# A one-core language-model tower: all four engine queues reordered, and five of the eighteen block sums moved from GpSimd to VectorE

### What does this kernel compute?

```python
h = token_W[x] * (x != 0) + pe[j - pad_num]          # scan over the first axis: skips after a separator
# attention over n with a relative bias, one head of width 64
q, k, v = split(layernorm(layernorm(h)) @ qkv_w + qkv_b)
attn = softmax(q @ k.T + bias_table[m - n + N - 1]) * scale
h = h + layernorm((attn @ v) @ proj_w + proj_b)
# experts: top 2 of 8, hidden width 128
x = layernorm(h)
w = softmax(top2(x @ Wg + bg + bias))
h = h + sum_e w[e] * (relu(x @ W1[e] + b1[e]) @ W2[e] + b2[e])
```

### What was edited?

Only the order lists, one function and three waits change. `gather(n)` on VectorE, one reduction over the eight experts, is used for blocks 7, 9, 11, 13, 15 and 17 instead of 17 alone; GpSimd's `gather`, three additions, keeps 0 to 6, 8, 10, 12, 14 and 16. VectorE's waits for the gather before it. `skip_values` waits for `s_vh`, since it now comes ahead of `value_parts`, and `skip_scores` for the second `s_h2`. SyncE's queue is as it was. The numbers of the functions' steps are unchanged.

```diff
@@ gpsimd
             def skip_values():
+                pool.wait_ge(s_vh, 1)
                 link(parts(vh_skip[:], lambda i: vs_part[:, i], vs_rest[:]))
...
-            table_values(); value_parts(); rsqrt1(0); skip_values(); rsqrt2(0); rsqrt1(1); skip_mix(); rsqrt2(1)
+            table_values(); skip_values(); value_parts(); rsqrt1(0); bias_parts(); rsqrt2(0); rsqrt1(1); skip_mix()
...
@@ vector
             def gather(n):
                 u, i = unit_of(n)
                 dve.wait_ge(s_prod, n + 1)
+                if n:
+                    dve.wait_ge(s_gather, n)
                 ins = dve.tensor_reduce(acc[:, i, :], prod[:, n % 2].rearrange("p e d -> p d e"), AX.X, ALU.add)
...
+            weigh(9); gather(9); weigh(10); choose_b(4); early_one_hots(); weigh(11); weigh(12); gather(11); weigh(13)
+            gather(13); weigh(14); read_look(0); weigh(15); gather(15); weigh(16); read_look(1); weigh(17)
+            read_look(2); gather(17)
@@ tensor
             def skip_scores():
                 pe_.wait_ge(s_egs, 1)
                 pe_.wait_ge(s_skrow, 1)
+                pe_.wait_ge(s_h2, 2)
...
-            first_layer(4, 4); look_up(0); first_layer(4, 5); second_layer(13); look_up(1); first_layer(4, 6); look_up(2)
-            first_layer(4, 7); take_high(EXPERTS * UNITS - 1); second_layer(14); second_layer(15); second_layer(16)
-            second_layer(17)
+            first_layer(4, 6); first_layer(4, 7); second_layer(13); take_high(EXPERTS * UNITS - 1); look_up(0)
+            second_layer(14); second_layer(15); second_layer(16); look_up(1); second_layer(17); look_up(2)
```

More of the change, by code:

```diff
@@ L973, in skip_key_rows @@
                 dve.tensor_copy(sk_pT[:], bank4h[0:SKK, 2 * SKT:2 * SKT + P]).then_inc(s_skTsb, 1)
-            one_hot_rows(0, NQ); spread_values(); skip_masks(); late_one_hots(); one_hot_rows(JBLK, 2 * JBLK)
-            one_hot_rows(NQ, JBLK); skip_blocks(); toeplitz_low(0); penalties(); flat_weights(); skip_columns()
-            values(); row_maxima(); toeplitz_low(1); split_exps(); w1_low(); minus_ident(); key_part(0); rows_a(0); part_low(0)
-            rows_b(0); rows_b2(0); rows_a(1); rows_c(0); rows_b(1); rows_b2(1); key_part(1); rows_c(1); gate_bias(); choose_a(0)
@@ L985, in _ @@
-            weigh(15); weigh(16); weigh(17); gather(17)
+            spread_values(); one_hot_rows(0, NQ); one_hot_rows(JBLK, 2 * JBLK); one_hot_rows(NQ, JBLK); skip_blocks()
+            late_one_hots(); toeplitz_low(0); toeplitz_low(1); penalties(); skip_columns(); row_maxima(); skip_masks()
+            minus_ident(); values(); split_exps(); flat_weights(); w1_low(); gate_bias(); key_part(0); rows_a(0)
+            part_low(0); rows_b(0); rows_b2(0); rows_a(1); rows_c(0); rows_b(1); rows_b2(1); key_part(1); rows_c(1)
@@ L1289, in look_up @@
                 ins.then_inc(s_look, 1)
-            pair_scores(); counts(); project_values(); pair_penalties(); weights(0); turn_exps(); scores(0)
-            attend(0, 2); embed(0); weights(1); attend(2, 4); embed(1); turn(0); scores(1); gate(0)
-            first_layer(0, 0); weights(2, 0, 1); first_layer(0, 1); skip_weights(); skip_scores(); first_layer(0, 2)
-            weights(2, 1, 3); first_layer(0, 3); scores(2); weights(2, 3, 4); first_layer(0, 4); scores(3); turn(1)
-            weights(2, 4, 5); gate(1); first_layer(0, 5); weights(2, 5, 8); skip_turn(); first_layer(0, 6); weights(3, 0, 1); first_layer(0, 7)
@@ L1308, in _ @@
-            first_layer(4, 7); take_high(EXPERTS * UNITS - 1); second_layer(14); second_layer(15); second_layer(16)
-            second_layer(17)
+            counts(); pair_scores(); pair_penalties(); project_values(); turn_exps(); scores(0); weights(0)
+            attend(0, 2); scores(1); weights(2, 0, 1); embed(0); attend(2, 4); weights(2, 1, 3); weights(2, 3, 4)
+            scores(2); weights(2, 4, 5); embed(1); turn(0); weights(1); gate(0); first_layer(0, 0); skip_weights()
+            first_layer(0, 1); weights(2, 5, 8); first_layer(0, 2); scores(3); first_layer(0, 3); skip_scores()
@@ new lines, in _ @@
+            first_layer(0, 4); weights(3, 0, 1); first_layer(0, 5); weights(3, 1, 3); first_layer(0, 6); turn(1)
+            skip_turn(); weights(3, 3, 5); first_layer(0, 7); attend(6, 4); first_layer(1, 0); weights(3, 5, 8)
+            first_layer(1, 1); gate(1); first_layer(1, 2); embed(2); first_layer(1, 3); embed(3); first_layer(1, 4)
+            attend(10, 4); first_layer(1, 5); second_layer(0); first_layer(1, 6); turn(2); first_layer(1, 7)
+            second_layer(1); first_layer(2, 0); attend(14, 4); first_layer(2, 1); gate(2); first_layer(2, 2)
```

57 lines of the change are left out of this document (26 added, 31 removed).

### What did one profiled run look like?

One profiled execution on the slowest core, in us unless ns is written; L12 is line 12 of the kernel. 1 busy time (PEld: TensorE's weight loads), 2 busy tenths in 40 slices (PEclk: granted clock), 3 DMA queues, 4 the chain that ended last, 5 costly groups with the idle time before them and its releaser, 6 DMA issues.

```text
span 124.9 us, 2801 instructions
## 1 busy us (share of the span) xinstructions
PE 93.4 (75%) x1001; PEld 52.5 (42%) x1001; DVE 75.6 (61%) x319; ACT 67.9 (54%) x134; POOL 61.8 (49%) x120
## 2 busy tenths in 40 slices
PE   0659998537999599969786997608997892995920
PEld 0315955312843365537333652205543360652710
DVE  6789789989940076999599629168241503720462
ACT  1697954313424769864848689107469884427000
POOL 3065069778584004360971565724458170681580
PEclk9999999965556999999999999995599999999995
DMA  1990000000000000000000000010000100004301
GB/s 34 260 387 20 0 0 0 5 0 0 3 0 4 5 0 0 3 0 5 0 0 5 0 0 5 0 42 0 0 0 9 41 0 0 5 0 110 105 0 42
DMA packets 5917, 3.41 MB, mean 27 GB/s; under 512 B 4911, under 2 KB 5264, under 8 KB 5904
## 3 DMA queue, kind: packets, MB, share of 16 engines
q1 hardware_dynamic: 5394, 2.93, 8.0%
q10 hardware_dynamic: 510, 0.31, 1.1%
HBM read 2.17 MB, written 1.06 MB: 26 GB/s over the span
## 4 chain that ended last, share of the span: by engine, by line
PE 32%; DVE 30%; ACT 12%; POOL 12%; issue 8%; DMA 3%; ACTq 1%; DVEq 0%; POOLq 0%
PE bank L1234 5%; PE bank L1261 4%; ACT hid_lo L654 4%; POOL half L522 4%; PE bank L1064 3%; DVE prod L941 3%; POOL rs L496 3%; DMA qkv_sb<-in_qkv_dram 3%; DVE pT L860 3%; PE bank L1258 2%; PE bank L1243 2%; ACT hid_hi L647 2%; POOL half L523 2%; PE bank L1084 2%; PE bank L1270 2%
## 5 line engine op out<-in xcount | busy, mean ns | idle before, releaser
L647 ACT ACTIVATE hid_hi<-bank,b_down 128x512 f16<-128x512 f32 (+1 forms) x40 | 26.0, 650 | 21.1 <-PE bank L1234 21.0
L654 ACT ACTIVATE hid_lo<-bank,b_col 128x512 f16<-128x512 f32 (+1 forms) x40 | 25.9, 649 | 0.0
L522 POOL TENSOR_TENSOR half<-prod 128x256 f32<-128x256 f32 x17 | 12.3, 726 | 27.3 <-DVE prod L941 23.5
L1243 PE MATMUL bank<-hid_hi,minus_h 128*128 128x512 f16 (+1 forms) x40 | 15.3, 384 | 6.7 <-ACT hid_hi L647 6.4
L941 DVE TENSOR_TENSOR prod<-bank,comb 128x512 f32<-128x512 f32 x18 | 12.2, 689 | 12.2 <-PE bank L1264 10.1
L1234 PE MATMUL bank<-xT,w_hi 128*128 128x512 f16 (+1 forms) x40 | 15.4, 385 | 1.3 <-ACT a_sb L625 0.7
L1234 PE MATMUL bank<-xT,w_lo 128*128 128x512 f16 (+1 forms) x40 | 15.1, 379 | 0.0
L1261 PE MATMUL bank<-w_hi,hid_hi 128*128 128x64 f16 x144 | 11.7, 199 | 0.0
L1261 PE MATMUL bank<-w_lo,hid_hi 128*128 128x64 f16 x144 | 11.6, 198 | 0.0
L1261 PEld LDWEIGHTS bank<-w_hi,hid_hi 128*128 128x128 f16 x144 | 9.5, 101 | 4.5 <-issue 4.5
L1243 PEld LDWEIGHTS bank<-hid_hi,minus_h 128*128 128x128 f16 x40 | 4.1, 102 | 16.0 <-ACT hid_hi L647 13.3
(11 more groups left out here) (243 smaller groups left out, 205.0 us busy)
## 6 DMA issues: line engine op xcount, KB each, us to landing
w_sb<-in_w1g_dram SPq DMA_DIRECT2D x1, 516.0 KB, 4.1
hankel<-in_bias_table_dram SPq DMA_DIRECT2D x1, 512.0 KB, 4.4
ids_all<-ids_scratch SPq DMA_DIRECT2D x1, 512.0 KB, 4.3
out_dram<-looked SPq DMA_DIRECT2D x2, 256.0 KB
out_dram<-fin_all SPq DMA_DIRECT2D x3, 128.0 KB
w_sb<-in_w2b_dram SPq DMA_DIRECT2D x1, 260.0 KB, 4.2
vec<-in_vecs_dram ACTq DMA_DIRECT2D x1, 104.5 KB, 4.1
vec<-in_vecs_dram ACTq DMA_DIRECT2D x1, 96.0 KB, 3.1
```

The costliest lines, as they stand in the source:

```text
L522: link(pool.tensor_tensor(half[:], prod[:, n % 2, 0:4], prod[:, n % 2, 4:8], ALU.add))
L647: act.activation(hid_hi[:, k % 2, e, 0:m], bank[n % LBANKS][:, 0:m], ACT.Relu, bias=b1_down[:, e:e + 1], scale=KEEP * HSCALE / (XSCALE * X ...
L654: act.activation(hid_lo[:, k % 2, e, 0:m], bank[n % LBANKS][:, 0:m], ACT.Relu, bias=b1_col[:, e:e + 1], scale=HSCALE / (XSCALE * XSCALE)). ...
L1243: mm(bank[n % LBANKS][:, 0:m], minus_h[:], hid_hi[:, k % 2, e, 0:m], start=False, stop=True, skip_group_check=True).then_inc(s_rest, 1)
```

### What were the times without the change?

| | us |
|---|---|
| median of 3 runs (lowest 126.0, highest 129.31) | 126.74 |
| the profiled execution | 126.71 |
| its span, first to last instruction | 124.9 |
| TensorE busy | 93.4 |
| VectorE busy | 75.6 |
| ScalarE busy | 67.9 |
| GpSimd busy | 61.8 |

### What was predicted before the run?

No engine was full; work waiting in queues behind other work made the time. 25.75 + 17.5 + 26.0 + 11.9 + 12.3 + 10.5 = 104.0, plus 2.35 last store and 1.8 from span to run: 108 us, own range 104 to 111.

### Faster or slower?

Change in run time: -17.5%.

The changed kernel takes 105.81 us in the median of four runs (104.3 to 107.25), the kernel before 126.79 beside it. Two of the four runs took 107.2 at a mean granted clock of 0.96 instead of 0.98, and the ratio leaves such runs out: 0.825 of the time, 95% interval 0.818 to 0.832. The profiled execution took 104.45 us, its span is 102.7, so times of stages are compared with 104.45.

What follows compares the result with a forecast made beforehand.

Steps and rivals of the forecast that it cites:

- Front: Start to first row scaling, 23.65 us before: 2.1 us slower, 25.75, with bounds +1.0 and +3.5.
- Stage 1: First row scaling to unit 1's first large hid_hi: 24.2 us to become 17.5, mainly by ending TensorE's low clock.
- The first hole named: Stage 1: VectorE stands 8.2 us before copying sk_pT, since skip_turn lies late in TensorE's queue.
- rival (b): TensorE's clock stays at 1.2 GHz through stage 1 as before: 113 us, chance 0.15.
- Stages 2 to 4: Units 1 and 2, unit 3, unit 4: 29.3, 19.8 and 17.8 us to become 26.0, 11.9 and 12.3.
- the walk: Going through all five queues in the new order with durations from the profile; bare, it would give 101.7 us.
- The second hole: Unit 3: ScalarE stands 5.6 us before choice_exp(3) through queueing; all of it goes, and the low clock behind it.
- Tail: End of last hid_lo to end of last fin_all: 7.8 us to become 10.5, bounds 8 and 12.
- The sums: Five sums at 1.02 us on VectorE against 1.8 on GpSimd: buys little, GpSimd having room in stages 2 and 3.
- (c): Last four stages: VectorE becomes the bound, 49 us of work at 75% busy, 65 against 60.7: 112 us, chance 0.12.
- (d): Each unit is set by its own chain of row steps, holes only move: 124 to 127 us, chance 0.04.
- (e): TensorE falls to low clock in the front and stays there through the units: 138 us, chance 0.03.

Runs made afterwards that it cites:

- e8: The changed kernel with the front of all four queues in the order of before: 101.72 us in the best run, 103.9 to 104.8 in three others.
- e11: The changed kernel with the front of before, even and odd sums untied, look-ups copied by ScalarE: 101.5 to 101.75 us in four of six runs, ratio 0.803.
- e7: The changed kernel with TensorE's idle stretch put back, scores(1), weights(1) and weights(2) behind turn(0): 111.9 to 112.4 us.
- e9: The kernel before with scores(1) and weights(2) ahead of turn(0), skip_weights and skip_scores set apart, skip_turn behind turn(1): 123.3 and 123.5 us, ratio 0.975.
- e5: The kernel before with only skip_turn moved up in TensorE's queue, behind scores(2): 126.74 and 126.83 us, the kernel before beside it 126.76.
- e3: The kernel before with rsqrt2(4) ahead of gather(4), choose_a(3) ahead of rows_c(4), choice_exp(3) behind hidden(3, 3): 122.34 us, ratio 0.963.
- e4: The kernel before with only the three look-ups moved from unit 4 behind the last first layer: 125.74 us, ratio 0.991.
- e12: The changed kernel with TensorE's second layers of units 3 and 4 close together again: 111.0 to 112.6 us, ratio 0.883.
- e10: The changed kernel with even and odd sums untied and look-ups copied by ScalarE: 103.9 to 104.1 us in four of six runs, ratio 0.822.
- e1: The changed kernel with blocks 7, 9, 11, 13, 15 and fin_all of units 2 and 3 on GpSimd again: 106.8, 107.6 and 108.3 us, ratio 0.848.
- e2: The kernel before with only the sums of blocks 7, 9, 11, 13, 15 and two fin_all moved to VectorE: 130.6 to 131.3 us, ratio 1.032.

### Why was the prediction right, and where it was not?

The time was 105.8 for a forecast of 108, inside its own range. The stages of the profiled run are together 3.6 us below the forecast's, 1.9 of it in stage 1. Step by step:

- **Front**, +2.1 forecast, +2.7 measured, and e8 shows that it was the order. Its parts are there as described: vp 1.7 later, skip_values ahead, and weights(0) behind the scores at 1.2 GHz. The first power's 0.4 us more behind p_lo were in no term. How long the front takes also hangs on TensorE's rate there, which was not the same in two runs of one front (e8, e11).
- **Stage 1**, 17.5 forecast, 15.6 measured. Pricing it by TensorE's clock was right: the low rate is worth 4.6 us of busy time in e7, and 20.9 us at granted 0.84 in e9 stand between 24.2 at 0.72 and 15.6 at 1.00. The terms that were mis-sized are the 1.9 for small matmuls, of which 1.0 was left (14.94 busy against 13.9), and the 1.7 for waits, of which 0.6 was. The first hole named, VectorE's 8.2 us for sk_pT, was a symptom: e5 removes most of it and wins nothing. That TensorE's clock stays low by itself, rival (b), did not come; e7 shows that it can, up to 36 us.
- **Stages 2 to 4**, 26.0, 11.9 and 12.3 forecast, 25.2, 11.3 and 11.6 measured: the surcharge over the walk was about 0.7 us too high each. The walk had choose_a(2) 0.3 us early; ScalarE waited 1.2 us for it. The second hole is shown (e3, 5.8 us). For stage 4 the prediction put the look-ups first, with 4.8 us of waits; e4 shows 2.3 from them, and e12 that stages 3 and 4 don't hold without the spreading. The steady pace in unit 4 that it named as a sign, 1.15 to 1.3 us from hid_hi to hid_hi, did not come: three of the seven steps took 1.6 to 1.8 us. Stage 2's 4.1 us were not tried alone; that the spreading made them is only argued from e12.
- **Tail**, 10.5 forecast, 10.3 measured, but by two roads at once: VectorE's chain as described, and below it TensorE's (e10).
- **The sums**, "this buys little": wrong. Put back, they cost 2.3 to 4 us (e1). The step that failed is the conclusion from "in stages 2 and 3 GpSimd has room": it has, but a sum and fin_all take 1.0 us longer on GpSimd where fin_k and the next sum wait behind them. How the 2.3 us come about is open. The two fin_all that went along were in no term either.
- **Rivals.** VectorE as the bound (c): its work in the last four stages was 51.0 us where 49 were forecast, and it fitted into 58.4 us, 87% busy, so the 75 to 80% that the prediction gave it as a limit was too careful; that it leads the chain now is right. (d) and (e) did not come. A low clock in the last two stages goes with 4 us more in e2, but the kernel before has runs as long itself.

The parts don't add up. Alone in the kernel before, the choice gives 4.5, the look-ups 1, stage 1's edit 3.3 and the sums nothing or less; the whole change gives 22.

### What carries over to other kernels?

In a queue-bound kernel take the longest wait of a profile as a question: ask what the engine waited for next, and remove it alone in one run, before it is put into a sum. Where several engines work off hand-written orders, single moves mostly shift the hole; price an order as a whole, by stages cut at events that both orders have. And a difference within the spread of the kernel's own runs (126.4 to 131.5 us beside e2) is not yet a cost of the edit, and a trace explains only the run that it was taken from (e1).
